# A recurrence beside context projections: the context load asked for ahead of a tile's inputs, its rounding half a unit later, the first loads in another order

## The chip, the cores and the metric

One core of one Trainium2 chip runs the whole program. The metric is device time in microseconds (us), the median of the runs shown. One execution was also recorded by the hardware profiler; the rows below are from it.

## The reference, cut to what matters

Two layers are chained. Layer 0 is an RWKV block on `x` (16 sequences, 100 steps, 512 channels): layer norm, token mixing, four projections (k, v, r, g) and a decay w, then for each head of 16 channels the recurrence

```
a   = k_l[..., :, None] * v_l[..., None, :]
out = einsum('bhs,bhst->bht', r_l, faaaa * a + s)
s   = a + w_l[..., None] * s
```

then a group norm, an output projection and channel mixing. Layer 1 is a perceiver block: latents (the result of layer 0) attend to `ctx_2048` (16 sequences of 361 rows) and to themselves, then an MLP. Its keys and values of the context, `ctx @ kv_w`, depend on nothing of layer 0, and so the kernel computes them beside the recurrence.

## The kernel before, in words

The program has stages: the projections of layer 0 (to about 340 us of the span), the recurrence with the context's keys and values beside it (to about 745 us), channel mixing, attention, the MLP. The change touches only the second.

**The recurrence.** The work is 16 tiles T (4 groups of sequences x 4 blocks of 128 channels), each of 4 units q, each of 2 halves h. I call a half a slot: slot = 2q + h, 0 to 7 in a tile. In a slot VectorE makes one outer product into PSUM (`outer`, L1744) and two scans (`scan`, L1754) into a ring of four buffers. GpSimd multiplies a finished unit by r (L1617), and TensorE sums it over channels (`sum_states`, L846, L850). ScalarE serves VectorE: for each slot it puts the start states into PSUM (`start_states`, L1293), and then issues, on its own DMA queue, the load of the values for the same half of the next unit, two slots ahead (`load_spread`, L357, 400 KB each, 8 in a tile). `outer` waits for both.

**The context.** Sequence s of the context belongs to tile T = s. Its raw load (`load_ctx`, L541, 722 KB) goes to one of two buffers. ScalarE rounds it (`split_ctx`, L1317), GpSimd takes the remainder (`low_ctx`, L1587), and during tile T + 1 TensorE makes four blocks of keys and three of values, one piece in each slot. ScalarE moves each result out of PSUM (`keep_ctx_keys`, L1324, in slots 0 to 3; `keep_ctx_values`, L1332, in slots 5 to 7), and SyncE stores it to DRAM: keys to `k_mid` (L545, 128 partitions, 182 KB each, 4 in a tile), values to `v_mid` (L549, 124 partitions, 248 KB each, 3 in a tile). Before the first key block of a tile is moved out, `keep_ctx_keys` waits at L1322 until all four key stores of the tile before have landed (`ck_stored`).

**The order of the work** is written out by hand, one list for each engine. ScalarE's list for one slot is: start states, values load, `place_keys` (slot 0), the keys or values of the context, the bonus (slot 6); after the two slots of unit q = 1 it does `split_ctx(T)`, and after those of q = 2 it does `keep_y(T - 1)`. In tiles 12 to 14 it also rounds weights of the next stage (L1367). SyncE's list decides the order on its DMA queue:

- slot 0: the third values store of context T - 2; for T from 4 to 7 a weight load of 1 MB for the next stage (`load_off_w`, L568). Just ahead of slot 0 it waits until TensorE is through with context T - 2, and issues `load_ctx(T)`.
- slots 1 to 4: the key stores of context T - 1.
- slots 6 and 7: the first two values stores of context T - 1.
- slot 6: `store_y(T - 1)` (L551): wait for y, store it, and then load the inputs of tile T + 3 with `load_tile` (L526): `rec_in` (800 KB) and the start states `s_in` (32 KB). The buffer is that of tile T - 1.

SyncE has no waits in tile 0, so its first loads go out as fast as they can be issued: context 0, the two context weights (1 MB each), context 1, tile 2, tile 3.

Of the kernel before, what the change touches and what calls it, by code (L numbers as in the profile page):

```python
# [32 lines left out]
CT = C // P  # L33
GROUPS = 4
# [22 lines left out]
TILES = GROUPS * CT  # L57
# [102 lines left out]
def rwkv_perceiver(nc, xT, ctxT, mask, edgeT, s0T, vecs, w_mix1, w_mix2, w_dec1, w_dec2, w_kvrg,  # L160
                   w_off, w_q, w_kv, w_out, w_mlp1, w_mlp2, heads, heads_sum, heads_back, out):
    with ExitStack() as ctx:
# [173 lines left out]
        def group_cols(dram, g):  # L336
            return dram[:, :, bass.ds(g * GT, GT)].rearrange("c p n -> p c n")
# [13 lines left out]
        def load_spread(queue, U, h):  # L351

            g, u = divmod(U, UNITS)
            ct, q = divmod(u, QUADS)
            n = (2 * U + h) % 4
            src = rec_mid[g, 1, ct, 32 * q:32 * q + 32].rearrange("(r i) n -> r (i n)", i=4)[:, 2 * h * GT:2 * h * GT + 2 * GT]
            queue.dma_start(values[n].rearrange("p i n -> p (i n)"), spread(src, 0, RS)).then_inc(values_in[n].sem, 16)  # L357

        def await_weights(eng, phase, n):
            eng.wait_ge(weights_in[n].sem, weights_due[phase, n])  # L360
# [145 lines left out]
        def _(sp):  # L506
# [19 lines left out]
            def load_tile(g, ct):  # L526
                sp.dma_start(rec_in[ct], rec_mid[g, :, ct].rearrange("k p n -> p k n")).then_inc(tile_in[ct].sem, 16)
                sp.dma_start(s0_in[ct], s0T[bass.ds(g, 1), :, ct].rearrange("o p q i b -> (o p) q i b")).then_inc(tile_in[ct].sem, 16)
# [11 lines left out]
            def load_ctx(s):  # L540
                sp.dma_start(ctx_s[s % 2][2][:, :, 0:CTX], ctxT[s].rearrange("c p n -> p c n")).then_inc(h_in[s % 2].sem, 16)  # L541

            def store_ctx_keys(s, m):
                sp.wait_ge(ctx_kept.sem, ctx_kept.at(s, m + 1))
                sp.dma_start(k_mid[s, :, m, :], k_out[m]).then_inc(ck_stored.sem, 16)  # L545

            def store_ctx_values(s, n):
                sp.wait_ge(ctx_kept.sem, ctx_kept.at(s, CT + n + 1))
                sp.dma_start(v_mid[s, :, n, :], v_out[n][0:KT_W, :]).then_inc(cv_stored[n].sem, 16)  # L549

            def store_y(T):  # L551
                g, ct = divmod(T, CT)

                sp.wait_ge(y_ready.sem, T + 1)
                sp.dma_start(y_mid[ct, :, g * GT:(g + 1) * GT], y_out).then_inc(y_stored[ct % 2].sem, 16)
                if g < GROUPS - 1:
                    load_tile(g + 1, ct)
                elif ct == 2:

                    for p in range(2):  # L560
                        sp.wait_ge(y_stored[p].sem, 32 * (GROUPS - 1))
                    sp.dma_start(y_s[2], group_cols(y_mid, 0)).then_inc(yg_in.sem, 16)

            def load_ctx_w(m):
                sp.dma_start(w_ctx[m][2], rows(w_kv[m])).then_inc(weights_in[5 + m].sem, 16)

            def load_off_w(n):
                sp.dma_start(w_off_s[n][2], rows(w_off[n])).then_inc(weights_in[n].sem, 16)  # L568
# [4 lines left out]
            for U in range(ALL_UNITS):  # L573
                T, q = divmod(U, QUADS)
                if q == 0 and 2 <= T < SEQS:

                    sp.wait_ge(ctx_full.sem, ctx_full.at(T - 2))
                    load_ctx(T)
                for h in range(HALF):
                    slot = q * HALF + h  # L580
                    if U == 0:
                        load_ctx_w(h)
                    if U == 1 and h == 0:
                        load_ctx(1)
                    if U in (1, 2) and h == 1:
                        load_tile(0, U + 1)
                    if 1 <= slot <= CT and T > 0:
                        store_ctx_keys(T - 1, slot - 1)
                    if slot == 0 and T > 1:
                        store_ctx_values(T - 2, 2)  # L590
                    if slot >= 6 and T > 0:
                        store_ctx_values(T - 1, slot - 6)
                    if slot == 6 and T > 0:
                        store_y(T - 1)
                    if slot == 0 and 4 <= T < 8:
                        load_off_w(T - 4)
            store_ctx_values(SEQS - 2, 2)
            store_y(TILES - 1)


# [599 lines left out]
        def _(act):  # L1200
# [84 lines left out]
            def start_states(U, h):  # L1285

                g, u = divmod(U, UNITS)
                ct, q = divmod(u, QUADS)
                if q == 0 and h == 0:
                    act.wait_ge(tile_in[ct].sem, 32 * g + 32)  # L1290
                if U > 0:
                    act.wait_ge(scanned.sem, scanned.at(U - 1, h + 1))
                af(ps_v.rearrange("p j (b l) -> p j b l", b=GB)[:, 2 * h:2 * h + 2, :, 0], s0_in[ct][:, q, 2 * h:2 * h + 2, :],  # L1293
                   ACT.Copy).then_inc(start_state.sem, 1)

            def keep_y(T):

                act.wait_ge(summed.sem, QUADS * (T + 1))
                if T > 0:
                    act.wait_ge(y_stored[(T - 1) % 2].sem, 16 * ((T - 1) // 2 + 1))  # L1300
                af(y_out, bank[4][:, 0:GT], ACT.Copy).then_inc(y_ready.sem, 1)

            def place_keys(T):

                if T > 0:
                    act.wait_ge(outer_ready.sem, outer_ready.at(QUADS * T - 1))
                af(bank[5][:, 0:GT], rec_in[T % CT][:, 0, :], ACT.Copy).then_inc(keys_placed.sem, 1)

            def keep_bonus(T):

                act.wait_ge(bonus_full.sem, T + 1)
                af(bonus, bank[4][:, 0:GT], ACT.Copy).then_inc(bonus_out.sem, 1)

            def split_ctx(s):

                act.wait_ge(h_in[s % 2].sem, 16 * (s // 2) + 16)
                af(ctx_s[s % 2][0][:, :, 0:CTX], ctx_s[s % 2][2][:, :, 0:CTX], ACT.Copy).then_inc(h_hi_set.sem, 1)  # L1317

            def keep_ctx_keys(s, m):

                if m == 0 and s > 0:
                    act.wait_ge(ck_stored.sem, 16 * CT * s)  # L1322
                act.wait_ge(ctx_full.sem, ctx_full.at(s, m + 1))
                af(k_out[m], bank[6 + (s * CHUNKS + m) % 2][:, 0:CTXE], ACT.Identity, bias=vcol("k_b", m)).then_inc(ctx_kept.sem, 1)  # L1324

            def keep_ctx_values(s, n):

                if s > 0:
                    act.wait_ge(cv_stored[n].sem, 16 * s)
                act.wait_ge(ctx_full.sem, ctx_full.at(s, CT + n + 1))  # L1330
                w = min(KT_W, CTXE - n * KT_W)
                af(v_out[n][0:w, :], bank[6 + (s * CHUNKS + CT + n) % 2][0:w, :], ACT.Copy).then_inc(ctx_kept.sem, 1)  # L1332

            def high_ctx_w(m):

                await_weights(act, "ctx", 5 + m)
                af(w_ctx[m][0], w_ctx[m][2], ACT.Copy).then_inc(kv_w_hi.sem, 1)

            for U in range(ALL_UNITS + SUM_LAG):
                T, q = divmod(U, QUADS)  # L1340
                if U < ALL_UNITS:
                    for h in range(HALF):
                        start_states(U, h)
                        if (U + 1) % UNITS == 0 and h == 0 and U + 1 < ALL_UNITS:
                            act.wait_ge(rec_stored.sem, 80 * ((U + 1) // UNITS + 1))
                        if U + 1 < ALL_UNITS:
                            load_spread(act, U + 1, h)
                        slot = q * HALF + h
                        if slot == 0:
                            place_keys(T)  # L1350
                        if T > 0 and slot < CT:
                            keep_ctx_keys(T - 1, slot)
                        if T > 0 and slot >= 5:
                            keep_ctx_values(T - 1, slot - 5)
                        if slot == 6:
                            keep_bonus(T)
                    if q == 1:
                        split_ctx(T)
                if q == 2 and T > 0:
                    keep_y(T - 1)  # L1360
                if U in (2, 3):
                    high_ctx_w(U - 2)
                n, turn = divmod(U - (GROUPS - 1) * UNITS, 3)
                if 0 <= n < 4 and turn == 2:

                    await_weights(act, "off", n)
                    af(w_off_s[n][0], w_off_s[n][2], ACT.Copy).then_inc(off_hi.sem, 1)  # L1367
# [711 lines left out]
```

## Time and profile before

| | |
|---|---|
| median of 3 runs | 1788.47 us (1787.52 to 1791.03) |
| the profiled execution | 1784.91 us, its span 1783.1 us |
| busy in the span: TensorE / VectorE / ScalarE / GpSimd | 89% / 58% / 40% / 28% |
| granted TensorE clock, mean over the span | 0.93 |
| DMA over the span | 217.53 MB, mean 122 GB/s |
| recurrence: first product, last scan | 338.8 us, about 743.5 us |

The profiled execution lies 3.6 us below the median. A slot without a wait takes VectorE about 2.8 us, so a tile 22.5 us. "Share" of DMA is the mean over 16 DMA engines.

### The profile page before, as it was taken

What the parts mean: (1) busy time and instruction counts of PE and PEld (TensorE: products, weight loads), DVE (VectorE), ACT (ScalarE), POOL (GpSimd) and SP (SyncE); (2) the same over time, 40 slices, a digit from 0 to 9 for tenths busy, and PEclk for the clock granted to TensorE, in tenths of its full rate; (3) what the DMA queues carried; (4) which work ended last, traced back from release to release, by engine and by line L of the source; (5) the groups of instructions that cost most, each with busy time, mean ns of one, the idle gap of its engine ahead of it and who ended that gap; (6) DMA issues with size and microseconds to landing.
All of it is one profiled execution on the core that took longest, in us unless ns stands there. A gap on an engine that the chain in (4) does not pass through costs nothing.

```text
span 1783.1 us, 25989 instructions
## 1 busy us (share of the span) xinstructions
PE 1579.6 (89%) x10096; PEld 1260.1 (71%) x10096; DVE 1039.2 (58%) x1788; ACT 709.5 (40%) x1486; POOL 507.5 (28%) x243
## 2 busy tenths in 40 slices
PE   4799999589888989888898878999999879999998
PEld 1678788467566666467777776676666658898998
DVE  3626535389778989756546535787778634222221
ACT  2343442323223333324324335877877623121211
POOL 0504314298777887700000011101000001111111
PEclk7698897889999999899998889999999889999999
DMA  4021210899999988611211116534434530202010
GB/s 165 19 93 37 74 74 19 255 278 277 280 274 263 277 263 249 210 60 54 93 56 37 56 66 173 127 107 112 116 103 105 189 116 1 74 1 74 0 37 19
DMA packets 133472, 217.53 MB, mean 122 GB/s; under 512 B 27120, under 2 KB 97392, under 8 KB 133360
## 3 DMA queue, kind: packets, MB, share of 16 engines
q1 hardware_dynamic: 113408, 162.88, 29.3%
q10 hardware_dynamic: 19952, 53.11, 10.4%
q8 instruction: 75, 1.23, 0.3%
q14 instruction: 37, 0.30, 0.1%
HBM read 159.08 MB, written 56.89 MB: 121 GB/s over the span
## 4 chain that ended last, share of the span: by engine, by line
PE 60%; DMA 13%; issue 10%; DVE 10%; ACT 4%; POOL 2%; ACTq 0%; SPq 0%; DVEq 0%; POOLq 0%
PE ps_all L759 15%; PE ps_all L760 14%; PE ps_all L761 13%; DMA ctx_raw<-ctxT 10%; PE ps_all L1070 3%; PE ps_all L1059 3%; PE ps_all L1145 3%; PE ps_all L1086 2%; DVE ring L1754 2%; DVE masked_s L1903 2%; DVE ps_all L1744 1%; POOL mixed_raw L1574 1%; DMA lat_raw<-x_mid 1%; DMA res_in<-x_mid 1%; ACT probs L1475 1%
## 5 line engine op out<-in xcount | busy, mean ns | idle before, releaser
L1617 POOL TENSOR_TENSOR ring<-ring,rec_in 128x1600 f32<-128x1600 f32 x64 | 232.3, 3631 | 78.4 <-DVE ring L1754 78.4
L1754 DVE TENSOR_TENSOR_SCAN ring<-rec_in,ps_all 128x400 f32<-128x400 f32 x256 | 238.7, 974 | 8.5
L1475 ACT ACTIVATE probs<-masked_s,row_min 100x472 f32<-100x472 f32 x256 | 174.3, 682 | 59.7 <-DVE row_min L1903 58.5
L1903 DVE CUSTOM_DVE_ANT_0 masked_s<-ps_all,mask_r 100x472 f32<-100x472 f32 x256 | 155.3, 644 | 61.6 <-PE ps_all L1059 61.6
L1744 DVE TENSOR_TENSOR ps_all<-ps_all,values 128x792 f32<-128x792 f32 x128 | 124.2, 970 | 77.9 <-ACT ps_all L1293 75.3
L1653 POOL TENSOR_TENSOR hid_hi<-hid,one 128x400 fp32r<-128x400 f32 x64 | 54.7, 855 | 350.4 <-ACT hid L1544 350.4
L1971 DVE TENSOR_TENSOR hid_lo<-hid,hid_hi 128x400 fp32r<-128x400 f32 x64 | 36.8, 575 | 200.7 <-POOL hid_hi L1653 200.7
L1544 ACT ACTIVATE hid<-ps_all,vec 128x400 f32<-128x400 f32 x64 | 38.1, 596 | 258.4 <-PE ps_all L761 258.4
L1574 POOL TENSOR_TENSOR mixed_raw<-mixed_raw,ext 128x1600 f32<-128x1600 f32 x16 | 67.6, 4259 | 205.7 <-DVE mixed_raw L1704 205.7
L1070 PE MATMUL ps_all<-heads_sb,probs 100*124 100x100 f32 x1024 | 111.1, 251 | 9.7 <-ACT pT L1481 7.3
L759 PE MATMUL ps_all<-w_cv_hi,ctx_hi 128*124 128x512 f32 (+1 forms) x192 | 89.3, 465 | 28.9 <-ACT v_out L1332 28.9
L1070 PEld LDWEIGHTS ps_all<-heads_sb,probs 100*124 100x124 f32 x1024 | 96.4, 139 | 24.1 <-issue 13.7
L759 PE MATMUL ps_all<-mid_hi,w_hi 128*128 128x400 f32 x256 | 90.6, 354 | 12.0 <-DVE mid_lo L1962 9.3
L759 PE MATMUL ps_all<-ctx_hi,w_ck_hi 128*128 128x364 f32 x256 | 89.7, 350 | 8.9 <-POOL w_ck_lo L1591 6.8
L1624 POOL TENSOR_TENSOR kk_raw<-kk_raw 128x400 f32<-128x400 f32 x16 | 14.2, 900 | 278.6 <-ACT kk_raw L1402 278.6
L760 PE MATMUL ps_all<-mid_hi,w_lo 128*128 128x400 f32 x256 | 89.1, 348 | 0.0
L761 PE MATMUL ps_all<-mid_lo,w_hi 128*128 128x400 f32 x256 | 88.8, 347 | 0.0
L760 PE MATMUL ps_all<-hid_hi,w_lo 128*128 128x400 f32 x256 | 88.0, 344 | 0.0
L761 PE MATMUL ps_all<-hid_lo,w_hi 128*128 128x400 f32 x256 | 87.9, 343 | 0.0
L759 PE MATMUL ps_all<-hid_hi,w_hi 128*128 128x400 f32 x256 | 87.9, 343 | 0.0
L761 PE MATMUL ps_all<-ctx_lo,w_ck_hi 128*128 128x364 f32 x256 | 85.7, 335 | 0.0
L760 PE MATMUL ps_all<-ctx_hi,w_ck_lo 128*128 128x364 f32 x256 | 85.6, 334 | 0.0
(279 smaller groups left out, 3954.9 us busy)
## 6 DMA issues: line engine op xcount, KB each, us to landing
values<-rec_mid ACTq DMA_DIRECT2D x126, 400.0 KB, 7.0
rec_mid<-rec_out SPq DMA_DIRECT2D x16, 800.0 KB, 3.6
rec_in<-rec_mid SPq DMA_DIRECT2D x16, 800.0 KB, 6.9
v_mid<-v_out SPq DMA_DIRECT2D x48, 248.0 KB
val_sb<-v_mid SPq DMA_DIRECT2D x16, 744.0 KB
k_mid<-k_out SPq DMA_DIRECT2D x64, 182.0 KB, 6.1
key_sb<-k_mid SPq DMA_DIRECT2D x16, 728.0 KB, 5.9
ctx_raw<-ctxT SPq DMA_DIRECT2D x16, 722.0 KB, 17.0
```

The source lines that it names most:

```text
L759: mm(ps, weights[0], moving[0], start=first, stop=False)
L760: mm(ps, weights[1], moving[0], start=False, stop=False)
L761: return mm(ps, weights[0], moving[1], start=False, stop=last)
L1059: last = mm(bank[a][0:LEN, 0:KEYS], q_sb[s % 2][rows_a, m, :], key_sb[s % 2][rows_a, m, :], start=True, stop=True)
L1070: done = nc.tensor.transpose(bank[4 + a % 2][0:KT_W, k * LEN:(k + 1) * LEN], src[0:LEN, k * KT_W:(k + 1) * KT_W], ident[0:LEN, 0:LEN])
L1475: af(probs[M % 2 * 4 + a][0:LEN, 0:KEYS], masked_s[a][0:LEN, :], ACT.Exp, bias=row_min[0:LEN, M % 2, a:a + 1], scale=-1.0, accum_out=row_s ...
L1574: tt(m, m, ext[:, :, :, 1:LEN + 1], ALU.add).then_inc(mixed_ready.sem, 1)
L1617: tt(ring[U % RING], ring[U % RING], spread(rec_in[T % CT][:, 2, :], 1, 4), ALU.mult).then_inc(weighed.sem, 1)
L1653: tt(hid_hi[f % 4], hid[f % 4], one.broadcast_to([P, GT]), ALU.mult).then_inc(hid_hi_set.sem, 1)
L1744: v.tensor_tensor(product, spread(by_seq(bank[5][:, 0:GT])[:, :, 0:LEN - 1], 1, 2), values[n].rearrange("p j (b l) -> p j b l", b=GB)[:, : ...
L1754: last = v.tensor_tensor_scan(ring[U % RING][:, i, :], w, bank[i][:, 0:GT], 0.0, ALU.mult, ALU.add)
L1903: v.tensor_tensor_reduce(masked_s[a][0:LEN, :], bank[a][0:LEN, 0:KEYS], mask_r[s % 2][0:LEN, :], 1.0, MASKED, ALU.add, ALU.min, accum_out= ...
```

## The change

SyncE no longer loads a tile's inputs behind `store_y`; it loads those of tile T + 2 in slot 3 of tile T, behind `load_ctx(T)`, ahead of the third and fourth key stores. The first loads go out as context weights, tile 2, context 1, tile 3. ScalarE rounds the context in slot 4, behind that slot's start states and values load, instead of ahead of them.

```
@@ SyncE, store_y(T)
                 sp.dma_start(y_mid[ct, :, g * GT:(g + 1) * GT], y_out).then_inc(y_stored[ct % 2].sem, 16)
-                if g < GROUPS - 1:
-                    load_tile(g + 1, ct)
-                elif ct == 2:
+                if g == GROUPS - 1 and ct == 2:
@@ SyncE, the loop over units and halves
                     if U == 0:
                         load_ctx_w(h)
-                    if U == 1 and h == 0:
+                    if U == 3 and h == 0:
                         load_ctx(1)
-                    if U in (1, 2) and h == 1:
-                        load_tile(0, U + 1)
+                    if U in (2, 4) and h == 1:
+                        load_tile(0, U // 2 + 1)
+                    if slot == 3 and 2 <= T < TILES - 2:
+                        load_tile((T + 2) // CT, (T + 2) % CT)
@@ ScalarE, the loop over units and halves
                         if slot == 6:
                             keep_bonus(T)
-                    if q == 1:
-                        split_ctx(T)
+                        if slot == 4:
+                            split_ctx(T)
```

## Rows read from the trace of the kernel before

**Rows 1.** The page: the chain that ended last, and DMA share in 40 slices.

```profile
PE 60%; DMA 13%; issue 10%; DVE 10%; ACT 4%; POOL 2%; ACTq 0%; SPq 0%; DVEq 0%; POOLq 0%
...
DMA  4021210899999988611211116534434530202010
```

**Rows 2.** Waits, 403 to 709.8 us: us in total, times, longest us.

```profile
ACT ctx_hi L1317 <- DMA ctx_raw<-ctxT: 63.1, 11, 8.1
DVE ps_all L1744 <- ACT ps_all L1293: 34.1, 12, 5.2
...
PE ps_all L759 <- ACT v_out L1332: 28.0, 10, 4.6
...
PEld ps_all L759 <- POOL ctx_lo L1587: 3.8, 4, 1.1
```

**Rows 3.** Busy us by stretch: PE, PEld, DVE, ACT, POOL, PEclk, DMA share, GB/s.

```profile
453.00:563.70 110.70, 94.21 (x504) 66.07 (x504) 88.68 (x96) 31.41 (x78) 79.21 (x30) 0.94 0.91 269
563.70:687.10 123.40, 113.35 (x630) 79.50 (x630) 110.46 (x121) 42.93 (x99) 98.05 (x35) 0.97 0.92 271
687.10:709.80 22.70, 21.73 (x125) 15.46 (x126) 22.15 (x25) 9.47 (x20) 17.02 (x7) 1.00 0.81 252
709.80:732.30 22.50, 20.53 (x122) 14.51 (x120) 21.95 (x25) 9.70 (x21) 19.72 (x7) 1.00 0.83 247
```

**Rows 4.** Timeline of ScalarE in tile 4: start us, us, what, idle before.

```profile
444.44 0.57 ACT L1324 ACTIVATE k_out<-ps_all,vec 128x364 f32<-128x364 f32 x1 [0.42 <-issue]
451.48 1.41 ACT L1317 ACTIVATE ctx_hi<-ctx_raw 128x1444 fp32r<-128x1444 f32 x1 [6.47 <-DMA ctx_raw<-ctxT]
```

**Rows 5.** Timeline of VectorE in tile 4, the products of slots 3 and 4.

```profile
446.57 0.96 DVE L1744 TENSOR_TENSOR ps_all<-ps_all,values 128x792 f32<-128x792 f32 x1
...
453.06 0.99 DVE L1744 TENSOR_TENSOR ps_all<-ps_all,values 128x792 f32<-128x792 f32 x1 [3.62 <-ACT ps_all L1293]
```

**Rows 6.** Timeline of SyncE, from tile 4 into tile 5: DMA issues.

```profile
454.57 2.19 SPq L527 DMA_DIRECT2D rec_in<-rec_mid  x1
...
461.20 3.53 SPq L541 DMA_DIRECT2D ctx_raw<-ctxT  x1
...
467.63 4.98 SPq L568 DMA_DIRECT2D w_fr_raw<-w_off  x1
472.65 6.12 SPq L545 DMA_DIRECT2D k_mid<-k_out  x4
```

**Rows 7.** The tile ctx_raw, 461 to 462 us: that one load's landing.

```profile
DMA to landing us min/median/max: 18.4/18.4/18.4
```

**Rows 8.** DMA, one values store alone (794 to 802 us): slices of 0.2 us, queue.

```profile
DMA  0000323421203231212222211000000000000000
...
q1 hardware_dynamic: 128, 0.25, 11.8%
```

**Rows 9.** DMA, two key stores alone, 761.8 to 766 us, slices of 0.105 us.

```profile
DMA  0000000028999500000000000699991000000000
```

**Rows 10.** DMA queues in one tile, 612.1 to 635.8 us: packets, MB, share.

```profile
q10 hardware_dynamic: 1153, 3.28, 46.9%
q1 hardware_dynamic: 2259, 3.22, 44.1%
```

**Rows 11.** The tile k_mid, 679 to 680.5 us: the fourth key store of tile 13.

```profile
L545 SPq DMA_DIRECT2D k_mid<-k_out x1: 320/320/320, 679.8 to 679.8; - x1
...
DMA to landing us min/median/max: 11.3/11.3/11.3
```

**Rows 12.** Timeline of ScalarE: a weight's rounding in tile 13, tile 14's first keys.

```profile
685.03 1.90 ACT L1367 ACTIVATE w_fr_hi<-w_fr_raw 128x2048 fp32r<-128x2048 f32 x1
...
697.05 0.55 ACT L1324 ACTIVATE k_out<-ps_all,vec 128x364 f32<-128x364 f32 x1
```

**Rows 13.** The tile ctx_raw, 343 to 344 us: context 1's load, issued at 343.1 us.

```profile
DMA to landing us min/median/max: 22.0/22.0/22.0
```

**Rows 14.** Timeline of ScalarE in tile 1: context 1 is rounded, no wait.

```profile
376.87 1.41 ACT L1317 ACTIVATE ctx_hi<-ctx_raw 128x1444 fp32r<-128x1444 f32 x1
```

## The prediction

> **What bounds the kernel now.** I read the chain first. TensorE has most of it, but 13% is DMA, and the slices with DMA share 8 and 9 are just those of the recurrence [rows 1]. So I looked at the waits of that stage. ScalarE waits 63.1 us for the raw context, before the rounding at L1317, and VectorE then waits 34.1 us for the start states that stand behind that rounding in ScalarE's list [rows 2]. The timelines show one such event: the last keys of tile 4 are moved out at 444.44, the context lands at 451.48 [rows 4], and VectorE's product of slot 4 comes 3.62 us late [rows 5]. TensorE's 28.0 us of waiting for `v_out` [rows 2] is the same event seen once more, since ScalarE empties its banks.
>
> Then I asked why the context is late, since this decides what an earlier request is worth. Four things speak.
>
> First, the periods. Cut at VectorE's product of slot 4, the stretch from 453.0 to 563.7 holds four tiles, 27.7 us each; from 563.7 to 687.1 five tiles, 24.7 us each; then two tiles of 22.7 and 22.5 us [rows 3]. VectorE alone needs about 22.5. The first four carry the 1 MB weight loads; the last two carry no `rec_in`. Nobody waits for those weights in these tiles, and still they cost 3.0 us each. A period that grows with bytes that nobody waits for is set by the transfers.
>
> Second, the queue. A context load issued at 461.20 [rows 6] lands 18.4 us later [rows 7], and the issues themselves take 2 to 5 us [rows 6], as if SyncE's queue were full.
>
> Third, the share is 0.91 and 0.92 [rows 3], not 1, which looks like room. But it is a mean over 16 engines, and one kind of store uses few of them. A values store alone never takes the share over 0.4 and mostly holds it near 0.2; its 11.8% of 8 us x 16 engines is 15 us of packet time, spread over some 4 us [rows 8]. That is four engines. Key stores alone fill all sixteen and are over in about 0.7 us [rows 9]. The Trainium skill ("DMA: Bandwidth & Descriptors", "Why a DMA increments its semaphore by 16 and not by 1") says that the engines used are the largest number up to 16 that divides the outermost sizes, and always the lowest numbered; 124 partitions give 4, and the trace agrees with its share near a quarter. If one believed the mean share alone, the sum would be that of the first rival.
>
> Fourth, the load of those four engines. In the tile from 612.1 to 635.8 a packet of SyncE's queue costs 0.441 x 16 x 23.7 / 2259 = 0.074 us, one of ScalarE's 0.469 x 16 x 23.7 / 1153 = 0.154 us [rows 10]. The values stores have 3 x 128 of SyncE's packets (128 each, rows 8), 96 for each of the four engines; the other 1875 spread to 117 each, and ScalarE's to 72 each. So twelve engines have 117 x 0.074 + 72 x 0.154 = 19.7 us of packets in 23.7 us, and four have 96 x 0.074 = 7.1 us more, 26.8 us. I read that as full: these packets overlap a little. **The recurrence is bound by four DMA engines from tile 3 to tile 13.** A transfer has landed when its slowest engine is through.
>
> **The change part by part.** It removes no byte and no instruction. It changes the order in one full queue, and one deadline.
>
> *Rounding in slot 4 behind the start states (L1317).* The context may come one slot later, 2.8 us, before VectorE stands. Gain 2.8 us, once: the next context is behind the same work as before, so with full engines each following period is again 27.7 or 24.7 us. If the engines had room it would be 2.8 us in each of about ten tiles. The 1.41 us of the rounding itself lie in ScalarE's slack, 31.41 us busy of 110.7 [rows 3]. GpSimd's remainder comes up to a slot later behind it, TensorE waits for it: 3.8 us in all so far, 1.1 at the longest [rows 2]. GpSimd has 79 of 110.7 us busy and TensorE 94 [rows 3], so I take 0; bounds 0 and 1.1 us in each of the last two tiles, 2.2.
>
> *Tile inputs behind the context load (L527, L528).* Before any given context, one `rec_in` less has passed: 512 rows and 16 completions, 33 packets for each engine, 33 x 0.074 = 2.4 us. Meanwhile VectorE is ahead, so one more values load, 9 x 0.154 = 1.4 us, has to be served. Net 1.0 us, again once. The s_in load moves with it, under 0.2 us; its two issues also move past the context load in SyncE's list, and are there ahead of two key stores. The tile's inputs themselves are asked for in slot 3 for two tiles later, some 13 slots or 36 us ahead; no wait.
>
> *The last key stores behind `rec_in`.* This is the new constraint. Before tile 14's first keys ScalarE waits at L1322 for the four key stores issued in tile 13. The fourth is issued at 679.8 and lands at 691.1 [rows 11]; ScalarE reaches that place at 697.05 [rows 12]. In the changed order all that was ahead of this store is still ahead of it: the inputs of tile 15 too, which came before the context and now come between. So it lands at 691.1 at the soonest, later by the values that a faster recurrence asks for. If the recurrence is ahead by G, that is 0.5 G (1.4 us of values for each 2.8 us). G + 0.5 G may not exceed 697.05 - 691.1 = 5.95, so **G is at most 4.0 us**. In tiles 4 to 12 the same wait will show, at slot 0, but there it only shares the time that the context took before: behind it ScalarE asks for less, and the engines still have work.
>
> *The rounding of `w_fr`.* In tile 13 its 1.90 us [rows 12] stand between the context and the start states. In the new order it is done while the context is still coming: up to 1.9 us more. With 2.8 + 1.0 + 1.9 = 5.7 the context would allow more than the key store does, so the key store's 4.0 decides, and this term is 0 to 1.7.
>
> *The first loads.* SyncE has no wait in tile 0; the order becomes tile 2, context 1, tile 3. Context 1 was issued at 343.1 and landed 22.0 us later [rows 13], at 365.1, and is rounded at 376.87 with no wait [rows 14]. Behind `rec_in` it lands 2.4 us later, or 5 at half the queue's rate: at most 370. Cost 0. If that cover were gone, ScalarE would stand at slot 4 of tile 1 by what is over 376.9.
>
> **The sum.** 4.0 us from the recurrence's end. The stages behind it start on its last y, and I let them follow one for one. The profiled execution, 1784.9, would be 1780.9; it lies 3.6 us below the median of the runs, so the median goes from 1788.5 to **1784.5 us**. Bounds of this case: 1.8 us (4.0 less 2.2 for TensorE) to 5.7 us (the key store's wait proves shorter).
>
> **The rivals.** *The engines have room, and the wait goes away.* For it speaks the mean share of 0.92. Then tiles fall to 22.6 us where the mean load allows it (the light ones), and the four heavy ones to 0.91 x 27.7 = 25.2: 4 x 2.5 + 5 x 2.1, and about 4 in tiles 3 and 4, together 24.5 us, so 1764. Against it: the 3.0 us that weights cost. I give it 0.1, and another 0.1 to a middle way, in which the four engines gain some from a fuller, steadier queue: 1770 to 1781.
>
> *The key stores become a real stop.* At L1322 in slot 0 ScalarE is held for the fourth key store; its values loads and start states stand behind it. Held for `rec_in`'s 2.4 to 5 us, and if by then the four engines run out of SyncE's work (the next values store wants ScalarE's slot 5 first), they idle and the time is lost in every tile. It decides from the point where they are empty while ScalarE stands. At 1 us in each of ten tiles, less the 4.0: 1794.5. For it: the fourth store already lands 11.3 us after its issue. Against it: the values and y stores of slots 6 and 7 and the next context are queued by then. 0.1.
>
> *Nothing that can be told:* the once-only gain is eaten by the later remainder or a changed clock, 1786.5 to 1789. 0.15. Forecast (1782.5 to 1786.5): 0.55.
>
> **How the numbers follow.** 0.2% is 3.6 us, about what a measurement of this kernel can tell from no change, so 1784.9 is the edge of faster. The forecast lies a little below it: I put 0.32 of its 0.55 on the faster side. With 0.2 from the two faster cases, faster is 0.52; same is 0.23 + 0.15 = 0.38; slower 0.1. The range leaves out the first rival and the slower one: 1772 to 1789.
>
> **What would show it.** Right: tiles 4 to 12 keep periods near 27.7 and 24.7 us at a DMA share of 0.91 or more; the product that waits is now slot 5's, and a second wait appears at slot 1 behind `k_out` at L1324, released by the key store to `k_mid`; VectorE's waits on ScalarE fall by about 4 us only. Wrong: periods under 24 us in tiles 8 to 12, a context that lands within 12 us of its issue, or VectorE waiting on `values`.

## The result, and the profile after

The changed kernel took 1778.92 us (median of 5 runs, 1773.23 to 1779.95) where the kernel before took 1787.52 us beside it (5 runs, 1784.93 to 1791.03). The ratio is 0.9948, interval 0.9927 to 0.9969: faster, by 5.5 to 13 us. With more runs the changed kernel took 1780.06 us (12 runs) against 1784.98 us (25 runs), ratio 0.9977, interval 0.9961 to 0.9992, which is 1.4 to 7 us. The medians differ by 8.6 and 4.9 us; a gain of 5.5 to 7 us of 1786 lies in both intervals. The profiled execution has a span of 1777.6 us, 5.5 less than before.

The waits of the changed kernel, for 403 to 709.8 us as in [rows 2] (engine, line, what it waited for: us in total, times, longest):

```profile
POOL ring L1617 <- DVE ring L1754: 61.9, 31, 3.9
ACT ctx_hi L1317 <- DMA ctx_raw<-ctxT: 54.2, 12, 7.4
ACT k_out L1324 <- DMA k_mid<-k_out: 45.2, 10, 7.2
...
DVE ps_all L1744 <- ACT ps_all L1293: 26.8, 16, 3.6
...
PE ps_all L759 <- ACT k_out L1324: 22.5, 9, 4.9
```

The wait for the context has fallen only from 63.1 to 54.2 us, and a wait of 45.2 us that [rows 2] do not have stands beside it, for the key stores. VectorE's own wait for ScalarE went from 34.1 to 26.8 us.

The stretches that answer to [rows 3], cut again at VectorE's product of slot 4 in tiles 4, 8, 13, 14 and 15 (PE, PEld, DVE, ACT, POOL busy, PEclk, DMA share, GB/s):

```profile
446.30:556.50 110.20, 90.48 (x487) 66.81 (x480) 89.54 (x97) 29.77 (x76) 78.86 (x28) 0.92 0.91 276
556.50:679.10 122.60, 112.64 (x637) 79.59 (x636) 111.05 (x122) 41.68 (x97) 98.86 (x35) 0.99 0.91 271
679.10:702.60 23.50, 22.64 (x131) 16.18 (x130) 22.15 (x25) 9.39 (x20) 19.75 (x7) 1.00 0.92 271
702.60:726.50 23.90, 22.75 (x136) 15.76 (x138) 22.18 (x26) 10.96 (x21) 19.83 (x7) 1.00 0.87 266
```

Four tiles of 27.6 us and five of 24.5, where before had 27.7 and 24.7: **the periods hardly moved.** Most of the gain was made ahead of them. From the first product (337.8 us) to slot 4 of tile 4 are 108.5 us now and were 114.3 (338.8 to 453.06, rows 5). But of these 5.8 us some 1.8 come from the place of the cut: VectorE's wait for the context used to fall just before slot 4's product, and now falls before slot 5's. Cut at slot 7's product, behind both places, the changed kernel is 3.9 us ahead in tile 4 and 6.0 in tile 13, and gives 1.3 back in tile 14. From first to last product the recurrence took:

```profile
L1744 DVE TENSOR_TENSOR ps_all<-ps_all,values x128: 965/967/992, 337.8 to 734.9; 128x792 f32<-128x792 f32 x128
```

397.1 us, where the same row of the kernel before has 338.8 to 740.7, 401.9 us. I use this length below, since it leaves the other stages out. (Lengths are taken from the starts to 0.01 us, so some differ by 0.1 from the starts as shown.)

The new wait in full, on ScalarE from tile 5's slot 0 to slot 4 (start us, us, what, idle before):

```profile
464.61 0.56 ACT L1324 ACTIVATE k_out<-ps_all,vec 128x364 f32<-128x364 f32 x1 [6.12 <-DMA k_mid<-k_out]
...
475.41 1.42 ACT L1317 ACTIVATE ctx_hi<-ctx_raw 128x1444 fp32r<-128x1444 f32 x1 [3.29 <-DMA ctx_raw<-ctxT]
```

and what VectorE had of it, at slot 1:

```profile
465.34 0.99 DVE L1744 TENSOR_TENSOR ps_all<-ps_all,values 128x792 f32<-128x792 f32 x1 [2.65 <-ACT ps_all L1293]
```

One long wait for the context has become two shorter ones, first for the key stores that now stand behind `rec_in`, then for the context.

### The profile page after: what moved, and what is told of

It is laid out like the page before. It is cut to its first block, busy times and chain, and to the rows that moved or that the text cites. A ratio compares the mean times of both kernels' runs of the same rounds, so it can differ in the third digit from the quotient of the medians.

```text
span 1777.6 us, 25989 instructions
## 1 busy us (share of the span) xinstructions
PE 1578.1 (89%) x10096; PEld 1263.9 (71%) x10096; DVE 1040.6 (59%) x1788; ACT 706.9 (40%) x1486; POOL 507.3 (29%) x243
## 3 DMA queue, kind: packets, MB, share of 16 engines
q10 hardware_dynamic: 19952, 53.11, 10.5%
## 4 chain that ended last, share of the span: by engine, by line
PE 67%; DMA 12%; DVE 8%; issue 6%; ACT 4%; POOL 2%; SPq 0%; ACTq 0%; DVEq 0%; POOLq 0%
PE ps_all L759 17%; PE ps_all L761 15%; PE ps_all L760 15%; DMA ctx_raw<-ctxT 6%; PE ps_all L1070 3%; PE ps_all L1059 3%; DMA k_mid<-k_out 3%; PE ps_all L1145 3%; PE ps_all L1086 2%; DVE masked_s L1903 2%; PE ps_all L846 1%; PE ps_all L790 1%; DMA lat_raw<-x_mid 1%; DMA res_in<-x_mid 1%; POOL mixed_raw L1574 1%
## 5 line engine op out<-in xcount | busy, mean ns | idle before, releaser
L1744 DVE TENSOR_TENSOR ps_all<-ps_all,values 128x792 f32<-128x792 f32 x128 | 124.6, 973 | 70.6 <-ACT ps_all L1293 65.9
L759 PE MATMUL ps_all<-ctx_hi,w_ck_hi 128*128 128x364 f32 x256 | 92.3, 360 | 29.7 <-ACT k_out L1324 22.5
L1070 PEld LDWEIGHTS ps_all<-heads_sb,probs 100*124 100x124 f32 x1024 | 96.9, 139 | 22.6 <-issue 12.4
L759 PE MATMUL ps_all<-w_cv_hi,ctx_hi 128*124 128x512 f32 (+1 forms) x192 | 85.0, 443 | 9.1 <-ACT v_out L1332 9.1
L759 PEld LDWEIGHTS ps_all<-ctx_hi,w_ck_hi 128*128 128x128 f32 x256 | 51.5, 201 | 52.6 <-ACT k_out L1324 32.3
```

Of the source, the lines that this page charges most:

```text
L759: mm(ps, weights[0], moving[0], start=first, stop=False)
L1070: done = nc.tensor.transpose(bank[4 + a % 2][0:KT_W, k * LEN:(k + 1) * LEN], src[0:LEN, k * KT_W:(k + 1) * KT_W], ident[0:LEN, 0:LEN])
L1744: v.tensor_tensor(product, spread(by_seq(bank[5][:, 0:GT])[:, :, 0:LEN - 1], 1, 2), values[n].rearrange("p j (b l) -> p j b l", b=GB)[:, : ...
```

## The experiments

### Is it four full DMA engines?

`v16_before` is the kernel before with the values stores on 128 partitions (L549), four rows of zeros more for each; three buffers are zeroed once (`...` marks what is cut from a line).

```
-v_mid = nc.dram_tensor("v_mid", [SEQS, KT_W, 3, C], ...)
+v_mid = nc.dram_tensor("v_mid", [SEQS, P, 3, C], ...)
-sp.dma_start(v_mid[s, :, n, :], v_out[n][0:KT_W, :])...
+sp.dma_start(v_mid[s, :, n, :], v_out[n])...
-sp.dma_start(val_sb[p][0:KT_W, 0:3, :], v_mid[s])...
+sp.dma_start(val_sb[p][0:KT_W, 0:3, :], v_mid[s, 0:KT_W])...
```

> The kernel before, with the values stores widened from 124 to 128 partitions (four rows of zeros more), and nothing else. Theory (four full DMA engines bound the recurrence): the 7.1 us of packets that these stores put on four engines in each tile become 1.8 us on each of sixteen, so light tiles fall from 24.7 to about 22.6 us (VectorE) and heavy ones from 27.7 to 23 to 25.5; the waits of ScalarE for the raw context nearly vanish; the whole kernel is 20 to 32 us faster than before. Rival (the engines have room, the context is late because it stands behind rec_in in the queue): the stores' spread matters little, under 3 us, and the waits for the raw context stay.

Measured: 1753.63 us against 1785.27, ratio 0.9825, interval 0.9799 to 0.9852: 31 us faster, with 3% more bytes in the stores that were touched. Four heavy tiles, then five light ones:

```profile
448.10:543.80 95.70, 89.15 (x509) 62.57 (x507) 88.50 (x97) 32.16 (x78) 79.89 (x29) 1.00 1.04 315
543.80:656.50 112.70, 107.38 (x620) 76.86 (x624) 109.96 (x121) 43.27 (x96) 97.95 (x35) 1.00 0.96 297
```

23.9 and 22.5 us a tile: the light ones are at VectorE's own pace. The share went from 0.92 to 0.96 and over. The granted clock is 1.00, where it was 0.94 and 0.97 [rows 3], and TensorE is busy 93% of the heavy tiles, where it was busy 85%. The waits, over the same 403 to 709.8 us:

```profile
ACT ctx_hi L1317 <- DMA ctx_raw<-ctxT: 10.1, 4, 5.0
...
DVE ps_all L1745 <- DMA values<-rec_mid: 4.9, 5, 1.3
```

One widened store by itself, issued at 764.5 us (762 to 772 us, slices of 0.25 us; the first burst is of loads issued before):

```profile
DMA  9999950000004798000010000000000000000000
```

Its packets are through in about 1 us at a share of up to 0.9, where the narrow store took some 4 us at a quarter [rows 8]. The theory holds, and the rival (under 3 us) falls. `v16_after` makes the same edit to the changed kernel.

> The changed kernel with the same widening. Theory: with room on all engines the order of the loads no longer matters, since a context lands well ahead of either place of the rounding: within 2 us of the widened kernel before, 20 to 32 us faster than before. Rival (order and deadline are what counts): it stays near the changed kernel, some 9 us faster than before, and 5 us or more from the widened kernel before.

Measured: 1748.79 us, ratio 0.982, interval 0.9782 to 0.9857; recurrence 338.3 to 707.6, 369.4 us, against 371.9 (338.1 to 710.0) without the change. Once the engines have room, the change is worth 2.5 us in the traces and next to nothing in the ratios (0.9825 and 0.982), but the two medians, of four runs each, lie 4.8 us apart. I had allowed 2 us. The traces' 2.5 us are of the size of the scatter told of below, and the few runs do not settle whether the order is worth nothing here; they do show that the 31 us come from the width of the stores.

`v_extra` goes the other way: the kernel before, with the first values store of each tile made twice.

```
 sp.dma_start(v_mid[s, :, n, :], v_out[n][0:KT_W, :]).then_inc(cv_stored[n].sem, 16)
+if n == 0:
+    sp.dma_start(v_again[s], v_out[0][0:KT_W, :]).then_inc(cv_stored[0].sem, 16)
```

The three places that wait for this store wait for both of them.

> The kernel before with one of the three values stores of each tile made twice, the second into a tensor that nobody reads: 4% more bytes in a tile. Theory: 32 packets more for each of the four full engines, 32 x 0.074 = 2.4 us in each tile from 3 on, about 2 in tiles 14 and 15, which now fill too: 26 to 33 us slower. Rival (bytes over sixteen engines decide): 4% of about 22 us, under 1 us a tile, and under 10 in all.

Measured: 1812.37 us against 1784.98, ratio 1.0163, interval 1.0136 to 1.019: 27 us slower; recurrence 429.2 us (337.3 to 766.5), also 27 more than before. Tiles 4 to 7, 8 to 12, and the one behind:

```profile
457.80:578.50 120.70, 96.21 (x504) 67.33 (x504) 88.90 (x96) 31.48 (x77) 79.09 (x29) 0.90 0.85 256
578.50:712.90 134.40, 116.31 (x630) 81.30 (x630) 110.45 (x120) 42.86 (x99) 100.28 (x36) 0.94 0.85 258
712.90:735.50 22.60, 22.00 (x108) 16.04 (x112) 22.02 (x25) 9.56 (x20) 14.75 (x6) 0.85 0.84 249
```

30.2 and 26.9 us a tile, 2.5 and 2.2 more than before, where the packets of one store on four engines gave 2.4. Note the share: it **fell**, from 0.91 to 0.85, while transfers bound the kernel harder. That fits twelve engines that wait for four. Only the 2 us I expected in each of the last two tiles did not come: they took 22.6 and 22.5 us.

### Does a tile's period follow its bytes?

`w_late` makes the four 1 MB weight loads in tiles 8 to 11.

```
-if slot == 0 and 4 <= T < 8:
-    load_off_w(T - 4)
+if slot == 0 and 8 <= T < 12:
+    load_off_w(T - 8)
```

> The kernel before with the four 1 MB weight loads in tiles 8 to 11 in place of 4 to 7. Theory: the periods of 27.7 us move with them, to tiles 8 to 12, the tiles 4 to 8 fall to about 24.7, and the recurrence stays within 2 us of 401.9. Rival (the first tiles are slow for another reason, such as the clock): the periods stay where they are.

Measured: 1787.12 us, ratio 0.9999, interval 0.9983 to 1.0016; recurrence 403.0 us (337.2 to 740.2). Tiles 4 to 7, then 8 to 11:

```profile
450.50:548.30 97.80, 90.97 (x504) 63.90 (x504) 88.39 (x96) 31.45 (x78) 77.44 (x29) 0.97 0.93 276
548.30:661.90 113.60, 94.40 (x505) 66.29 (x504) 88.59 (x97) 31.46 (x78) 81.65 (x30) 0.94 0.89 265
```

24.5 and 28.4 us. The slow tiles went with the weights, and the sum stayed, as it does when a full server gets the same work in another order. Tiles that are slow for another reason are ruled out.

### The parts of the change

`split_only` is the kernel before with the rounding of the context in slot 4 and nothing else (the ScalarE part of the diff).

> The kernel before with the rounding in slot 4 alone; all loads as before. Theory: 2.8 us once, and up to 1.9 us from the rounding of w_fr in tile 13, 4.7 in all; heavy periods stay near 27.7 and light ones near 24.7, VectorE's waits move to slot 5, and no wait for the key stores appears, since rec_in is not ahead of them. Rival (the deadline is worth a slot in each tile): 2.8 us in ten tiles, 20 us or more.

Measured: 1782.0 us, ratio 0.9985, interval 0.9964 to 1.0006, which by itself does not exclude no change; recurrence 396.8 us (338.2 to 734.9), 5.1 less than before. The nine tiles:

```profile
446.80:555.80 109.00, 91.86 (x497) 64.61 (x490) 88.81 (x97) 30.07 (x76) 78.96 (x28) 0.92 0.94 276
555.80:680.50 124.70, 114.74 (x635) 81.20 (x634) 110.58 (x121) 42.17 (x97) 98.81 (x35) 0.96 0.91 269
```

27.3 and 24.9 us. A slot more of time for each context is gained once, not ten times; the rival's 20 us are not there. The rounding of the weight in tile 13, which stood behind the context in the kernel before (685.03, rows 12), is now done ahead of it:

```profile
677.01 1.91 ACT L1367 ACTIVATE w_fr_hi<-w_fr_raw 128x2048 fp32r<-128x2048 f32 x1
...
682.61 1.42 ACT L1317 ACTIVATE ctx_hi<-ctx_raw 128x1444 fp32r<-128x1444 f32 x1 [3.62 <-DMA ctx_raw<-ctxT]
```

Its waits, 403 to 709.8 us:

```profile
ACT ctx_hi L1317 <- DMA ctx_raw<-ctxT: 76.3, 13, 9.4
...
DVE ps_all L1744 <- ACT ps_all L1293: 30.8, 11, 5.6
```

The wait for the context grew, from 63.1 [rows 2] to 76.3 us, in a kernel that is no slower. ScalarE's waits for VectorE's ring (at L1293) fell over the same stretch from 107.7 to 39.4 us, so much of this is idle time that has changed its place. One miss: I expected no wait for the key stores. From 403 to 700 us there are four, 8.3 us in all.

`load_only` moves the tile inputs to slot 3 and nothing else (the SyncE part, with the first loads as before).

> The kernel before with the tile inputs loaded in slot 3 for two tiles ahead, and the rounding and the first loads as before. Theory: 1 to 3 us faster, since the context has one rec_in less ahead of it once; periods as before; the wait for the fourth key store appears at slot 1 in the heavy tiles. Rival (rec_in ahead of the context was what made it late): the waits for the raw context fall by half or more and 10 us or more are gained.

Measured: 1781.59 us, ratio 0.9982, interval 0.9963 to 1.0001; recurrence 398.9 us (340.2 to 739.0), 3.0 less than before, the upper end of what I expected. Its waits:

```profile
ACT ctx_hi L1317 <- DMA ctx_raw<-ctxT: 50.2, 12, 6.6
DVE ps_all L1744 <- ACT ps_all L1293: 29.4, 13, 4.7
...
ACT k_out L1324 <- DMA k_mid<-k_out: 16.4, 6, 4.1
```

The wait for the context fell from 63.1 to 50.2 us and 16.4 came back behind the key stores, the exchange that the theory describes. 5.1 and 3.0 are more than the change's 4.8, but these are single profiles; what limits both together is looked into below.

`first_only` has the first loads alone in their new order.

> The kernel before with the first loads alone in the new order. Theory: nothing; recurrence within 1.5 us of 401.9, context 1 rounded without a wait. Rival (the later context 1 delays tile 1, or the earlier tile 2 helps): a change of 3 us or more in tiles 1 and 2.

Measured: 1786.2 us against 1786.63, ratio 1.0006, interval 0.9986 to 1.0025: nothing that can be told, though the interval would also allow 3 us more. Context 1 landed at 368.6 us and was rounded at 375.76 with no wait, as expected. But the one profile has 405.1 us (338.3 to 743.4), 3.2 more than before and more than the 1.5 I allowed. Up to slot 7 of tile 2, where the order of the first loads acts, the kernel is not behind (0.6 us ahead in tile 1, level in tile 2); it falls 1.0 us behind in tile 3 and 3.9 by tile 8, where the two programs are the same. That looks like scatter, but one profile does not exclude an effect of 3 us, and with it 5.1 + 3.0 - 3.2 would be just the change's 4.8. Repeated profiles of one kernel, below, lie 1.3 and 2.2 us apart.

### What limits the gain: the key stores

`rec_last` is the changed kernel with the tile inputs asked for in slot 5, behind all four key stores.

```
-if slot == 3 and 2 <= T < TILES - 2:
+if slot == 5 and 2 <= T < TILES - 2:
     load_tile((T + 2) // CT, (T + 2) % CT)
```

> The changed kernel with the tile inputs loaded in slot 5, behind all four key stores. Theory (the wait for the key stores only shares the time that the engines need anyway): that wait, 45.2 us in the changed kernel, goes to under 5 us, VectorE's waits at slot 1 vanish and those at slot 5 grow by as much, and the recurrence stays within 2 us of 397. Rival (rec_in ahead of the key stores costs time in each tile): 5 us or more are gained.

Measured: 1775.35 us, ratio 0.9945, interval 0.9926 to 0.9963; recurrence 394.8 us (338.1 to 732.9), 2.3 below the changed kernel's 397.1 and more than the 2 I allowed. The waits:

```profile
ACT ctx_hi L1317 <- DMA ctx_raw<-ctxT: 68.4, 12, 8.6
DVE ps_all L1744 <- ACT ps_all L1293: 27.6, 11, 5.0
ACT k_out L1324 <- DMA k_mid<-k_out: 10.5, 3, 4.7
```

45.2 us of waiting for the key stores became 10.5, not the under 5 that I expected, and the context's wait took up 14. Tiles 4 to 7 and 8 to 12:

```profile
446.20:553.60 107.40, 91.55 (x503) 65.25 (x496) 88.87 (x98) 30.25 (x76) 78.92 (x28) 0.95 0.93 282
553.60:676.40 122.80, 115.14 (x636) 81.34 (x639) 110.47 (x122) 41.22 (x97) 98.87 (x35) 0.94 0.91 271
```

The nine tiles behind slot 4 of tile 4 take 230.2 us here and 232.8 in the changed kernel. Neither theory had that quite right. The rival wanted 5 us or more, which is not seen in the trace, though the medians of these runs lie 4.7 us apart (1775.35 and 1780.06); mine wanted nothing. I repeated both kernels.

> The changed kernel once more, unchanged, to size its gain against more runs. Theory: the recurrence, first to last product, takes 397 us as in its first profile, against 401.9 before, and the whole is 4 to 6 us faster than before; the rest of the 8.6 us between the first medians was scatter. Rival (something outside the recurrence gains too): 8 us or more again.

Measured: the 1780.06 us and the ratio 0.9977 told above; recurrence 398.4 us (336.5 to 734.9), 3.5 below the kernel before. The rival, 8 us or more again, is not borne out.

> The kernel with the tile inputs behind all four key stores, once more, unchanged. Theory (what it gained over the changed kernel, 2.3 to 3.6 us in the recurrence, is real, since tile 14 no longer waits for key stores that stand behind rec_in): recurrence 394 to 396 us. Rival (the two orders are equal and profiles scatter by 2 us): 396 to 399 us.

Measured: 1778.81 us against 1786.63, ratio 0.9956, interval 0.9938 to 0.9975; recurrence 392.6 us (339.2 to 731.8), even below what I expected. So the order with the inputs last has 394.8 and 392.6 us, the changed kernel 397.1 and 398.4. Having the last two key stores behind `rec_in` costs 2 to 6 us in these four profiles. The ratios of whole runs (0.9945 and 0.9956, against 0.9948 and 0.9977) do not tell the two orders apart by themselves: `rec_last_again` has the shortest recurrence of them and a profiled time of 1781.98 us.

`v16_rec_last` puts both together, for the best version.

> The widened values stores together with the changed order and the tile inputs in slot 5. Theory: with room on all engines this is no better than the two widened kernels: recurrence 369 to 372 us, the whole within 3 us of the widened changed kernel. Rival (order still counts in the four heavy tiles): 366 us or less.

Measured: 1751.85 us, ratio 0.9824, interval 0.9795 to 0.9852; recurrence 370.1 us. No better than `v16_after`, as expected (370.1 us and 369.4; the medians lie 3.1 us apart). Both beat the kernel before and the changed one by some 28 to 36 us, and the edit that does it is the width of a store.

## Why the prediction was right

**What bounds the kernel: right.** Four DMA engines, full, read out of two queue rows and one lonely store. Spreading the stores took 31 us off, loading them more put 27 us on, and the price of one store on four engines, 2.4 us a tile from the profile of before, was measured as 2.2 to 2.5. The sum of packets was less exact than that: it gave the four engines 26.8 us in a tile of 23.7, so only its margin is borne out. The Trainium skill's rule on how many engines a transfer uses ("DMA: Bandwidth & Descriptors", "Why a DMA increments its semaphore by 16 and not by 1") is borne out by that: 124 partitions behave as four engines, 128 as sixteen.

**A gain once, not in each tile: right.** The table has how far each kernel is ahead of the kernel before, in us from its own first product to the product of slot 7, behind every place where a context is waited for. It is worked out from the starts at L1744.

| | tile 3 | 4 | 8 | 12 | 13 | 15 |
|---|---|---|---|---|---|---|
| changed kernel | 2.0 | 3.9 | 5.3 | 4.0 | 6.0 | 4.7 |
| `after_again` | 2.0 | 3.7 | 3.7 | 2.5 | 4.7 | 3.4 |
| `split_only` | 1.9 | 2.6 | 2.2 | 3.0 | 5.1 | 5.1 |
| `load_only` | 2.3 | 2.5 | 1.3 | 1.3 | 3.0 | 3.0 |
| `first_only` | -1.0 | -1.5 | -3.9 | -3.4 | -3.2 | -3.2 |
| `rec_last` | 2.4 | 4.8 | 5.0 | 7.0 | 8.3 | 7.0 |
| `rec_last_again` | 2.3 | 4.9 | 4.9 | 7.7 | 10.4 | 9.3 |

The terms can be read in it. The later rounding was priced at 2.8 us: `split_only` is 2.6 ahead in tile 4 and still 3.0 in tile 12. The weight's rounding was priced at up to 1.9 us in tile 13: 2.1 came there. The inputs behind the context were priced at 1.0: `load_only` has 1.3 in tile 12 and 3.0 at the end, mis-sized low or within the scatter. The changed kernel is 3.9 ahead in tile 4 (3.7 in its second profile), where 3.8 were priced, and 6.0 (4.7) in tile 13, where 5.7 were. Not all comes once, though: the two kernels with the inputs last gain another 2 to 3 us between tiles 4 and 12. Of the signs I had named, the periods, the share of 0.91 and the waits at slots 1 and 5 came; VectorE's waits on ScalarE fell by 7.3 us, not by about 4.

**The size: 4.0 forecast.** The recurrence gave 4.8 us in the first pair of profiles and 3.5 with the second profile of the changed kernel; the medians gave 8.6 and 4.9. The range, 1772 to 1789, held the result. The first median's other 3 to 4 us did not repeat. The stages outside the recurrence scatter by more than that: span less recurrence is 1381.2 us before and 1380.5 after, but 1377.3 in `split_only` and 1387.2 in `load_only`, whose stages there are the same code. That the first median owes its surplus to them is not shown.

**The step that set the number failed**, and 4.0 came near by luck. "G is at most 4.0 us" rests on the key stores before tile 14: once ScalarE has to wait for them, the recurrence can be no further ahead. The wait came as priced: the fourth store landed at 693.0, where 691.1 and half of G give 693.1, and ScalarE stood 2.87 us for it.

```profile
692.97 0.56 ACT L1324 ACTIVATE k_out<-ps_all,vec 128x364 f32<-128x364 f32 x1 [2.87 <-DMA k_mid<-k_out]
...
705.17 1.42 ACT L1317 ACTIVATE ctx_hi<-ctx_raw 128x1444 fp32r<-128x1444 f32 x1 [5.01 <-DMA ctx_raw<-ctxT]
```

But it held up nothing. VectorE made its next product, slot 1's, at 694.23 with no wait. The kernel before made it at 701.24, 6 us later when the starts of the recurrence are lined up, so the lead there was 6 us and not 4: ScalarE had the slack for 2.87 us. What VectorE waited for came later, at slot 5, behind context 14:

```profile
694.23 0.97 DVE L1744 TENSOR_TENSOR ps_all<-ps_all,values 128x792 f32<-128x792 f32 x1
...
706.75 0.99 DVE L1744 TENSOR_TENSOR ps_all<-ps_all,values 128x792 f32<-128x792 f32 x1 [1.17 <-ACT ps_all L1293]
```

Context 14, issued at 687.0, took 18.2 us to land; before, it was issued at 691.7, took 11.8, and was there at 703.5, ahead of ScalarE. I had no term for that. So the weight's rounding, which I had cut to between 0 and 1.7 by the key stores' limit, came in full, and the missing term, 1.3 us given back in tile 14, brought 6.0 back to 4.7. Why context 14 is slower is open. The inputs of tile 15 now pass one tile later, but `load_only` has that too, and there it took 14.4 us; in `split_only`, which does not have it, 13.2. In neither did VectorE wait in tile 14.

The same key stores do cost something from tile 5 on, where I said that the wait "only shares the time that the context took before". With them ahead of `rec_in`, `rec_last` and `rec_last_again` are 7.0 and 7.7 us ahead in tile 12, the two profiles of the changed kernel 4.0 and 2.5. My reading is that an earlier deadline in the chain lets the queue grow less deep, and that each us of depth is a us gained once; the depth itself was not measured.

**The rivals.** That the wait goes away fell: the periods stayed, and `v16_before` shows what room on the engines would have given. That the key stores become a real stop, 1 us in each of ten tiles, had some of its mechanism right and its size wrong: 2 to 6 us in all, inside the gain.

## What to carry to other kernels

Divide the packets of a stretch among the engines that they use before trusting a mean share: transfers on few engines can be the bound at a share of 0.85, and more of them lower it. Against a full queue, an earlier request or a later deadline bought most of its time once here; the period changed only with the work of the fullest engines. After a move, read the next deadlines in the list, here the key stores and the next context, and ask of each whether the engine that waits has slack: a wait of 2.87 us cost nothing, one of 5.01 us cost 1.2. And when a wait changes its place, cut the periods behind both places, or the cut itself shows a gain.

## What the runs showed of the hardware that I had not expected

With the stores spread, the heavy tiles ran at 315 GB/s with a share of 1.04 (`v16_before`, 448 to 544 us), over the 256 to 282 GB/s of the kernels bound by four engines; what would stop it there was not tried.

And the same program varies more than one recurrence profile shows: the kernel before ran from 1779.4 to 1794.8 us over its 22 last runs, and equal code outside the recurrence took from 1375.5 us (`after_again`) to 1387.6 (`rec_last_again`) in the profiles. The granted clock over the span was 0.932 and 0.922 in these two. The 22 runs go the same way: the five fastest had clocks of 0.929 to 0.932, the five slowest 0.922 to 0.926. So time and granted clock move together from run to run; which is the cause was not tested.
